# ScalarE's order in a group of heads: the maxima's high part behind the third exponentials

### What does this kernel compute?

```python
# x: (4, 512, 256), float32
def attention(x, w_qkv, w_o):
    qkv = einsum('bsh,oh->bso', x, w_qkv)          # 16 heads, head_dim 16
    q, k, v = split(qkv)
    scores = einsum('bhqd,bhkd->bhqk', q, k) / sqrt(16)
    scores = where(causal, scores, finfo.min)
    probs = softmax(scores, axis=-1)
    attn = einsum('bhqk,bhkd->bhqd', probs, v)
    return einsum('bsh,oh->bso', merge_heads(attn), w_o)

def moe(x, router_w, W1, W2):                      # T = 2048 tokens, 16 experts, D_FF 512
    top_vals, top_ids = top_k(x @ router_w, 2)
    combine = scatter(softmax(top_vals), top_ids)
    for e in range(16):
        out = out + combine[:, e:e+1] * (silu(x @ W1[e]) @ W2[e])
    return out

x = layernorm(x + attention(x, w_qkv, w_o))
x = layernorm(x + moe(x, router_w, W1, W2))
```

### Which lines change?

ScalarE issues the same instructions in a group, in another order. The high part of the next group's maxima comes directly behind the third exponentials (n == 2), then the copy of the previous group's outputs. The three copies of weight halves stand behind the exponentials 0, 3 and 5; before they stood behind 0, 2 and 4. The programs of the other engines are as they were.

```diff
             for g in range(GROUPS):
                 for n in range(UNITS):
                     exponentials(g, n)
-                    if n % 2 == 0:
-                        half_high(PER_GROUP * g + n // 2)
+                    if n == 2 and g + 1 < GROUPS:
+                        maxima_high(g + 1)
                     if n == 2 and g > 0:
                         output_copy(g - 1)
-                    if n == 3 and g + 1 < GROUPS:
-                        maxima_high(g + 1)
+                    if n in (0, 3, 5):
+                        half_high(PER_GROUP * g + (0, 3, 5).index(n))
             output_copy(GROUPS - 1)
```

### What did one profiled run look like?

The page is one execution under the profiler, slowest core; times in us unless marked ns, Lnnn a source line. Parts: engine busy times, 40 slices in busy tenths (PEclk is TensorE's granted clock), DMA queues, the critical chain, the costliest instruction groups (busy, mean ns, idle before and its releaser), DMA issues. The chain is left out here.

```text
span 561.3 us, 10808 instructions
## 1 busy us (share of the span) xinstructions
PE 423.9 (76%) x3583; PEld 281.4 (50%) x3587; DVE 273.9 (49%) x630; ACT 218.8 (39%) x368; POOL 252.8 (45%) x303
## 2 busy tenths in 40 slices
PE   3997799999899999976775310799989989999200
PEld 1662444444344444433664210788878878878200
DVE  2636555556675555613988781233323333333194
ACT  3540355556665555672331320122222322222245
POOL 2000244444655444461376764555545545542150
PEclk9996577779997777888856555799999999999755
DMA  8797124344443433224164200322212222221544
GB/s 292 256 307 212 38 77 115 80 130 107 138 122 95 122 86 107 68 82 134 60 149 108 80 1 2 85 74 74 80 58 75 80 69 75 75 74 41 165 162 149
DMA packets 47722, 60.39 MB, mean 108 GB/s; under 512 B 6138, under 2 KB 37258, under 8 KB 47690
## 3 DMA queue, kind: packets, MB, share of 16 engines
q1 hardware_dynamic: 42122, 47.58, 29.3%
q0 software_dynamic: 5568, 12.37, 7.5%
HBM read 40.80 MB, written 18.90 MB: 106 GB/s over the span
## 5 line engine op out<-in xcount | busy, mean ns | idle before, releaser
L707 DVE TENSOR_REDUCE m<-ps 128x1 f32<-128x512 f32 (+3 forms) x176 | 103.7, 635 | 67.7 <-PE ps L984 67.4
L1136 PE MATMUL ps<-hold_q,w 128*128 128x128 bf16 x1128 | 91.0, 225 | 0.1
L580 ACT ACTIVATE w<-ps 128x1024 f32<-128x1024 f32 (+1 forms) x64 | 58.9, 922 | 59.9 <-PE ps L1002 59.9
L460 POOL TENSOR_SCALAR_AFFINE_SELECT w<-w 128x256 f32<-128x256 f32 x64 | 26.1, 408 | 124.6 <-ACT w L580 124.4
L1136 PEld LDWEIGHTS ps<-hold_q,w 128*128 x1128 | 76.5, 99 | 10.6 <-issue 0.4
L882 DVE TENSOR_TENSOR wqkv<-wqkv 128x512 bf16<-128x512 f32 x47 | 32.6, 694 | 92.8 <-ACT wqkv L630 92.8
L981 PE MATMUL ps<-w,hold_q 66*128 66x512 bf16 (+3 forms) x256 | 71.1, 351 | 7.1 <-DMA hold_q<-maskb 4.1
L510 POOL DMA_INDIRECT hold_v<-x_scr,gidx x47 | 45.1, 961 | 61.6 <-PE ps L1124 56.8
L1149 PE MATMUL ps<-w,wqkv 128*128 x564 | 69.5, 272 | 0.4
L630 ACT ACTIVATE wqkv<-ps 128x512 f32<-128x512 f32 x47 | 28.1, 598 | 106.3 <-PE ps L1136 106.3
L1002 PE MATMUL ps<-hold_q,w 68*128 68x512 bf16 (+3 forms) x256 | 61.2, 354 | 4.6 <-DMA hold_q<-mrow 3.7
(11 more groups left out here) (144 smaller groups left out, 512.8 us busy)
## 6 DMA issues: line engine op xcount, KB each, us to landing
hold_w<-W_dram SPq DMA_DIRECT2D x32, 512.0 KB, 4.9
q_scr<-w SPq DMA_DIRECT2D x16, 256.0 KB, 3.1
k_scr<-w SPq DMA_DIRECT2D x16, 256.0 KB, 3.3
hold_q<-q_scr SPq DMA_DIRECT2D x16, 256.0 KB, 3.8
w<-k_scr SPq DMA_DIRECT2D x16, 256.0 KB, 4.5
w<-y_scr SPq DMA_DIRECT2D x4, 1024.0 KB, 9.0
ax<-xT_dram SPq DMA_DIRECT2D x4, 512.0 KB, 7.5
x_scr<-hold_q SPq DMA_DIRECT2D x4, 512.0 KB, 4.8
```

Source lines behind the costliest of these rows:

```text
L580: act.activation(dst, src, ACT.Exp, scale=1.0 / HD ** 0.5).then_inc(exp_done, 1)
L707: dve.tensor_reduce(m8[:, g % 2, heads[0]:heads[-1] + 1, i], bank, X, ALU.max).then_inc(bank_free, 1)
L1136: ins = pe.matmul(ps[:, 2 + k, f * P:(f + 1) * P], w1[:, bass.ds(e, 1), o:o + P].rearrange("p o n -> p (o n)"), xgT[:, k, (r * KC + c) * P ...
```

### What were the times without the change?

| | before |
|---|---|
| median of three runs | 560.35 us (560.35 to 563.65) |
| the profiled execution: time / span | 563.2 us / 561.3 us |
| mean granted clock of TensorE over the span | 0.819 |
| busy: TensorE / VectorE / ScalarE / GpSimd | 76% / 49% / 39% / 45% |
| 126 to 168 us: TensorE busy, granted clock | 36.98 of 42 us, 0.99 |
| 168 to 240 us: TensorE busy, granted clock | 65.69 of 72 us, 0.77 |

### What was expected?

TensorE was taken to bound the kernel during the sixteen groups of heads; about 13 us of waits off 560.35 gave 547, and a small part of up to 30 us from the clock gave 542 us, between 520 and 552.

### What happened to the run time?

Faster: a run takes 6.9% less time than it did.

| | before | after |
|---|---|---|
| median | 560.61 us (4 runs, 560.35 to 563.65) | 520.79 us (4 runs, 519.32 to 521.85) |
| profiled execution: time / span | 563.2 / 561.3 us | 521.63 / 519.2 us |
| mean granted clock of TensorE over the span | 0.819 | 0.857 |

The change makes the kernel faster: the ratio of after to before is 0.9312, with a 95% interval of 0.9278 to 0.9346, or about 40 us. TensorE, VectorE and GpSimd run the same instructions in the same order as before.

What follows compares the result with a forecast made beforehand.

Steps and rivals of the forecast that it cites:

- Why TensorE waited, and that the wait would go: Before the transposes of outputs, TensorE waits for VectorE's low part behind ScalarE's late high part; the whole wait goes.
- The wait's own worth: TensorE's idle time before the transposes of outputs: 13 waits with 13.4 us in all, so about 13 us saved.
- The clock's share: In about ten groups TensorE's clock falls, 3 us each; closing the gap may spare up to 30 us, small part counted.
- The way to the other side: Denser TensorE gets the lower clock over whole groups: 3 us more in each of fourteen, about 589 us; slower 0.04.

### Why was the prediction right in direction and too small?

**Why TensorE waited, and that the wait would go: right.** The forecast said that TensorE's wait ahead of the transposes of outputs hung on ScalarE, which wrote the high part of the next group's transposed maxima late; VectorE's low part came only behind it, and only then was the PSUM bank free that the transposes write. It said that the change would take this wait away, and that nothing new would end last there. After the change no idle time is left ahead of these transposes in the thirteen groups that had waited for VectorE, and the copy of outputs ends in time (153.26 against 153.75). With only the high part moved, and the weight halves in their old places, the kernel took 523.72 us, against 520.79 for the whole change.

**The wait's own worth: right mechanism, a little small.** The forecast took about 13 us for the wait, from 13 idle stretches with 13.4 us in all. A full-clock group went from 10.44 to 9.22 us, 1.22 us and not 1.03, because the profile counts idle time from the modelled end of the last matmul. From start to start the distance fell from 1.26 to 0.06 us. Over twelve groups that is 14.6 us. The Trainium skill (TensorE: Matmul & The Clock Gate, "Step-by-step: what each phase is for") says that the drain of one matmul overlaps the filling of the next. The trace agrees: the transposes now start 0.06 us after the start of a matmul recorded with 0.22 us.

**The clock's share: this step failed, by its size.** The forecast saw groups of 10.44 us at full clock and of 13.49 us with a fall in each, saw that the fall came about half a microsecond behind the idle stretch, put up to 30 us on it and then counted "on a small part": the step from 547 to 542 us is 5 us. It was most of the 30 us. A period is the time from one group's transposes to the next group's; the twelve periods between the transposes of those thirteen groups lost 24.4 us to the lower clock before (149.7 against 12 times 10.44), and none after (110.6 us, clock 1.00). So 560.6 us became 520.8 and not 542. The rows of the kernel before had the price of a fall, 3 us, and showed that it came just behind the idle stretch. They could not show that the stretch was its cause, since the groups that kept the clock had the same idle 1.03 us ahead of the transposes. That closing it would spare every fall in these periods came out only when it was closed.

**Main cause of the outcome.** The larger part of the gain is the clock that TensorE kept because its idle microsecond in each group went, about 24 us, and the smaller the wait itself, about 15 us, over the twelve periods of the two profiled executions; the one of before was 2.6 us slower than its median, so in the medians the clock's part is nearer to 22 us (an estimate, 24.4 less 2.6, if that excess was all clock). Three runs show it. With ScalarE's old order and useless matmuls in the idle stretch the wait for VectorE stayed (periods of 10.42 us), the clock stayed at 1.00, and the kernel took 536.72 us where the unchanged kernel took 559.28 on the same chip, 22.6 us less. With the new order and an idle stretch of 0.93 us put back into TensorE's program alone, the clock fell again, in seven of twelve periods (up to 13.42 us each), and the kernel took 555.52 us, which its interval does not separate from the kernel before. With the weight halves moved and the maxima left, the stretch was 0.51 us, the clock held in all twelve periods, and the kernel took 529.38 us against 559.28: half of the idle time gone gave 30 us, of which some 24 us were the clock.

**The way to the other side.** The forecast's strongest case for a slower kernel was that a denser TensorE would be granted the lower level for longer. The opposite happened: TensorE was busy 107.9 of 110.6 us (98%) after the change, against 134.6 of 149.7 (90%) before, and its clock was 1.00 against 0.82.

**What stays open.** An idle stretch of the same length does not bring the clock down in every group: before, three of twelve periods kept 10.4 us with the same 1.03 us of idling, and with 0.93 us put back five of twelve kept it. What decides it in a given group was not tried. The runs also changed the one stretch and TensorE's whole idle time in a group together, so they do not tell which of the two the clock answers to. Nor was it worked out how much of the last three groups' 4.1 us is the clock, which was 0.92 there after the change and 0.80 before.

### What carries over to other kernels?

Where TensorE bounds a stage, look at the granted clock beside the idle time: a recurring idle stretch of a microsecond cost 1.2 us directly and some 2 us more a group through the clock. If the same group of instructions takes two different times in one trace, price the shorter one for the change and try a run with the gap filled; it tells the clock's part from the wait's. In a ring of buffers shared by several producers, a 0.25 us operation that frees a buffer belongs ahead of longer work that nobody waits for.

### What did the runs show of the hardware?

- TensorE's granted clock fell from 1.00 to 0.50 in the kernel before although TensorE was busy 134.6 of 149.7 us (90%). How often went with the length of the one recurring idle stretch, in twelve successive periods of each kernel: 0.51 us, no period lengthened; 0.61 us, one; 0.93 us, seven; 1.03 us, nine. Each count is from one execution, so a trend is shown and no threshold; another execution of the kernel with 0.51 us took 534.88 us at a mean clock of 0.854, against 528.63 us at 0.866, so falls may have come there as well. The Trainium skill (TensorE: Matmul & The Clock Gate, "A second HAM failure mode: psum-queue depth-cycling") describes short idle times between groups of matmuls that make the clock swing between its two levels. The trace agrees, with 0.50 and 1.00, where the idle time came from a turn of PSUM banks.
- A fall cost 3.05 us a group: 13.49 against 10.44 us with the same instructions.
- The time of the kernel before varies more between executions than that of the changed one, along with the mean clock: 554.42 us at 0.835 to 561.11 us at 0.828 in six executions on one chip, against 519.32 us at 0.869 to 521.85 us at 0.860 in four.
- Doing more work can be faster: with 112 useless matmuls in the idle stretches the kernel took 536.72 us in place of 559.28, 22.6 us less.
